# Edge tiles gathered once into a ring of 56 places, found by tables, in a graph layer with experts

### What does this kernel compute?

```python
h = layernorm(x) @ Wn.T + bn                       # one row of 256 for each node
e = edge_attr @ We.T + be                          # 128 numbers for each edge
a = leaky_relu(sum((h[src] + e) * attn, -1), 0.01) # one score for each edge
a = exp(a - segment_max(a, dst)[dst])
a = a / (segment_sum(a, dst)[dst] + 1e-16)
x = x + relu(segment_sum(h[src] * a, dst))
x = x + experts(layernorm(x))
```

### What was edited?

Each edge tile is gathered once, in its own order, into one ring of 56 places. GpSimd works in groups of seven tiles, and a table of the last step of each group tells when a group's places are free. Each step finds its place in the ring, its dot product and its node tile by tables that are loaded into registers on TensorE and VectorE. The first stage no longer gathers the sources by steps and writes the new tables. The loads of the chunk tables and of most edge rows are issued on ScalarE's queue, and the scoring runs two steps later in a chunk.

```diff
+        self.group, self.ring = 7, 8
+        self.slots_in = self.group * self.ring
+        self.groups = self.dot_chunks * CHUNK_STEPS // self.group
...
-        rows = [sb(f"gathered{i}", [P, G, W]) for i in range(3)]
+        rows = sb("gathered", [P, z.slots_in * W])
+        scores_of = rows[:, W - 1:z.slots_in * W]
...
         def _(pool):
-            def group(chunks):
-                for i, n, c in chunks:
...
-                    for g in range(G):
-                        if g % 4 == 0:
-                            if not early(c, 3):
-                                pool.wait_ge(step_summed, (c - 3) * G + g + 4)
...
-                        pool.indirect_dma_start(rows[i][:, g, 0:W], None, D["table"][:, :],
-                                                bass.IndirectOffsetOnAxis(of(g), 0)).then_inc(gathered[i], 16)
+            def pairs(n):
+                for k in range(4):
+                    q = 4 * n + k
+                    for h in range(2):
+                        if not early(q, 4):
+                            pool.wait_ge(space, 2 * q + h - 7)
...
+                        if not early(q, 1):
+                            pool.wait_ge(gathered[h], 16 * GT * q)
+                        for u in range(GT):
+                            at = (2 * k + h) * GT + u
...
+                            pool.indirect_dma_start(rows[:, at * W:(at + 1) * W], None, D["table"][:, :],
+                                                    bass.IndirectOffsetOnAxis(of, 0)).then_inc(gathered[h], 16)
...
         def _(sp):
+                    for h in range(2):
+                        sp.wait_ge(step_summed, sp.value_load(turns[0:1, ds(m + 2 * k + h, 1)], min_val=1, max_val=z.table))
+                        sp.sem_inc(space, 1)
...
         def _(v):
-                    for g in range(g0, g1):
-                        if ahead:
-                            edge_dots(*ahead, g, g + 1)
-                        op = nc.vector.tensor_copy(aligned[:, g:g + 1], dots[:, ds(columns[g], 1)])
...
-                    nc.vector.tensor_tensor(raw[:], rows[i][:, :, W - 1], aligned[:], ALU.add).then_inc(raw_ready, 1)
+                        for h in range(2):
+                            v.wait_ge(gathered[h], v.value_load(table[0:1, 3 * G + h:3 * G + h + 1], min_val=16 * GT,
+                                                                max_val=16 * GT * NQ))
...
+                    v.load(quarter[0:4], table[0:1, G + at:G + at + 4])
+                    v.load(quarter[4:8], table[0:1, 2 * G + at:2 * G + at + 4])
+                    for g in range(4):
+                        column = v.snap(quarter[g], min_val=0, max_val=LEAD + z.table - 1)
+                        slot = v.snap(quarter[4 + g], min_val=0, max_val=(z.slots_in - 1) * W)
+                        op = nc.vector.tensor_tensor(raw[:, at + g:at + g + 1], dots[:, ds(column, 1)],
+                                                     scores_of[:, ds(slot, 1)], ALU.add)
...
-                return quarters + [
-                    lambda: (raw_scores(), scores()), forward, backward, ends_forward, ends_backward,
-                    lambda: (open_segment(), open_rise()), lambda: (end_columns(), first_segments()), last_segments,
-                    centre, nothing, nothing, nothing]
+                return [
+                    lambda: dot_quarter(0), lambda: dot_quarter(1), lambda: (dot_quarter(2), raw_scores(0)),
+                    lambda: (dot_quarter(3), raw_scores(1)), lambda: (keep(), raw_scores(2)), lambda: raw_scores(3), scores,
+                    forward, backward, ends_forward, ends_backward, lambda: (open_segment(), open_rise()),
+                    lambda: (end_columns(), first_segments()), last_segments, centre, lambda: None]
...
-                v.load(regs, table[0:1, :])
-                return ([v.snap(r, min_val=0, max_val=(z.node_tiles - 1) * W) for r in regs[0:G]],
-                        [v.snap(r, min_val=0, max_val=LEAD + z.table - 1) for r in regs[G:]])
+                v.load(regs, table[0:1, 0:G])
+                return [v.snap(r, min_val=0, max_val=(z.node_tiles - 1) * W) for r in regs]
...
         def _(act):
+                        if with_tables and g == 5:
+                            act.wait_ge(step_added, c * G + 1)
...
+                            load_tables(act, (i + 2) % 3, c + 2)
+                        if with_edges and g in (8, 11):
+                            load_edges(act, c + 3, g // 11)
...
         def _(pe):
+            def load_slots(i, n):
...
+                pe.load(regs, offsets[3 if n is None else (i + 2) % 3][0:1, 2 * G:3 * G])
+                return [pe.snap(r, min_val=0, max_val=(z.slots_in - 1) * W) for r in regs]
...
-                nc.tensor.matmul(sums[g % RING][:, 0:S], onehot[:, g % RING, :], rows[i][:, g, 0:S],
+                nc.tensor.matmul(sums[g % RING][:, 0:S], onehot[:, g % RING, :], rows[:, ds(slots[g], S)],
...
+                    slots = load_slots(i, None if early(c, 1) else n)
                     for g in range(G):
-                        tile(i, c, g)
-                        if not last and g == 8:
+                        tile(i, c, g, slots)
+                        if not last and g == 10:
                             turn_scores(c + 1)
-                        if not last and g == 9:
+                        if not last and g == 11:
                             turn_ends(c + 1)
-                        if not last and g == 12:
+                        if not last and g == 14:
                             turn_back(c + 1)
```

More of the change, by code:

```diff
@@ L62, in __init__ @@
         self.table = self.step_blocks * P
+        self.group, self.ring = 7, 8
+        self.slots_in = self.group * self.ring
+        self.groups = self.dot_chunks * CHUNK_STEPS // self.group
+        assert self.groups * self.group == self.dot_chunks * CHUNK_STEPS and self.groups % self.ring == 0
+        assert self.chunks * CHUNK_STEPS == self.table
         self.pad_edges = self.table * P
@@ L93, in prepare @@
     pad_node = NT * P - 1
-    assert 0 < K - z.tiles <= P
+    assert 0 < K - z.tiles <= P and TL // P == B - 1
+    assert all(t * 1171 >> 16 == t // z.slots_in and t * 9363 >> 16 == t // z.group for t in range(K))
     with ExitStack() as ctx:
@@ L172, in _ @@
[L172 to L178 removed]
+            dst_rows, C = D["dst_rows"], K // CHUNK_STEPS
@@ L200, in _ @@
             for b in range(B):
-                d = rows[:, b, 0, :]
+                d = rows[:, b, :]
                 for m, at, differs in ((1, 0, ALU.is_gt), (2, P - 1, ALU.is_lt)):
@@ L332, in _ @@
             link(nc.vector.tensor_copy(rows[:], rows_i[:]))
-            d = rows[:, :, 0, :]
+            d = rows[:]
             nc.vector.tensor_copy(tail[:], d[:, :, P - 1])
@@ L495, in _ @@
             pe.wait_ge(near_ready, 1)
-            for m, one in enumerate((near_row, column)):
-                last = nc.tensor.transpose(psW[0][0:B, m * P:(m + 1) * P], one[:], T["ident"][:])
+            for m, one in enumerate((near_row, column, ring_row, tile_f)):
+                nc.tensor.transpose(psW[0][0:B, m * P:(m + 1) * P], one[:], T["ident"][:])
+            last = nc.tensor.transpose(psW[1][0:B, 0:P], turn_f[:], T["ident"][:])
             last.then_inc(near_turned, 1)
@@ L506, in _ @@
             pe.wait_ge(pos_ready, 1)
-            pe.wait_ge(offs_ready, 2)
-            for n, table in enumerate((starts, rows)):
+            for n, table in enumerate((starts, src_f)):
                 for q in range(ceil_div(B, 4)):
@@ L599, in edges @@
         ZC = z.experts * z.slots // (2 * ZP)
-        assert z.experts * z.slots == ZC * 2 * ZP and 3 + ZC < DC - 1
+        assert z.experts * z.slots == ZC * 2 * ZP and ZC % 4 == 0 and 1 + ZC // 4 < NQ // 4 - 1
         ZW = z.dim
@@ new lines, in load_edges @@
+        def load_edges(engine, c, half):
+            if not (early(c, 1)):
+                engine.wait_ge(half_dotted, 2 * c + half - 1)
+            at = c * G + half * H
+            if early(c, DC - 1) or not isinstance(c, int):
+                engine.dma_start(ea[half][:], edges_v[:, ds(at, H), :]).then_inc(ea_loaded[half], 16)
+            else:
+                full = min(H, z.tiles - 1 - at)
+                if full > 0:
+                    engine.dma_start(ea[half][:, 0:full, :], edges_v[:, at:at + full, :]).then_inc(ea_loaded[half], 16)
+                if 0 <= full < H:
+                    engine.dma_start(ea[half][0:z.last_edges, full, :], edge_attr[z.edges - z.last_edges:z.edges, :])\
+                      .then_inc(ea_loaded[half], 16)
@@ L683, in without_edges @@
-            def without_edges(chunks):
-                for chunk in chunks:
-                    indices(*chunk)
-                    chunk_masks(*chunk)
-            sp.dma_start(offsets_of(3), offs_v[:, :, 0:G]).then_inc(first_offsets, 16)
-            in_threes(sp, 0, 3, with_edges)
-            sp.wait_ge(zeros_set, 2)
-            in_threes(sp, 3, 6, with_zeros)
```

(75 more changed lines are left out.)

214 lines of the change are left out of this document (117 added, 97 removed).

### What did one profiled run look like?

One profiled execution on the slowest core, in us unless ns is written; L12 is line 12 of the kernel. 1 busy time (PEld: TensorE's weight loads), 2 busy tenths in 40 slices (PEclk: granted clock), 3 DMA queues, 4 the chain that ended last, 5 costly groups with the idle time before them and its releaser, 6 DMA issues. The chain is left out here.

```text
span 3237.4 us, 56761 instructions
## 1 busy us (share of the span) xinstructions
PE 2529.6 (78%) x9025; PEld 1725.8 (53%) x9025; DVE 2112.1 (65%) x9709; ACT 1912.2 (59%) x4950; POOL 1912.8 (59%) x1951
## 2 busy tenths in 40 slices
PE   6937777777777777777777677775895999999997
PEld 5724444434344434434444343442684888888886
DVE  6766666666666666666666666674794666666665
ACT  3646566566666566566566566675883555555554
POOL 4077777777777777777777777777272222222222
PEclk8967666677766677677666767777656999999999
DMA  6666666566666666666555555544484212222210
GB/s 196 198 191 172 171 171 171 162 181 171 171 168 171 168 171 171 172 171 175 150 158 158 157 158 159 159 123 119 144 270 115 61 49 52 71 59 69 73 32 15
DMA packets 439742, 459.05 MB, mean 142 GB/s; under 512 B 88524, under 2 KB 370179, under 8 KB 439487
## 3 DMA queue, kind: packets, MB, share of 16 engines
q0 software_dynamic: 109776, 244.14, 27.8%
q1 hardware_dynamic: 302731, 186.22, 20.2%
q10 hardware_dynamic: 26980, 26.23, 2.6%
HBM read 388.31 MB, written 76.38 MB: 144 GB/s over the span
## 5 line engine op out<-in xcount | busy, mean ns | idle before, releaser
L619 POOL DMA_INDIRECT gathered<-node_rows,chunk_src x1616 | 1546.7, 957 | 492.3 <-issue 440.8
L1019 PE MATMUL sums<-gathered,onehot 128*128 128x257 f32 x3328 | 1439.0, 563 | 455.7 <-DVE node_sums L870 205.3
L1019 PEld LDWEIGHTS sums<-gathered,onehot 128*128 128x128 f32 x3328 | 779.4, 268 | 930.4 <-issue 397.1
L949 ACT ACTIVATE onehot<-dist,prob,neg_prob 128x128 f32<-128x128 f32 x1664 | 805.8, 484 | 508.2 <-PE sums L1019 501.6
L870 DVE TENSOR_TENSOR node_sums<-sums,node_sums 128x257 f32 x1560 | 648.7, 416 | 71.1 <-DVE node_sums L870 33.9
L938 ACT ACTIVATE dist<-iota,neg_pos 128x128 f32<-128x128 f32 x1664 | 643.8, 387 | 8.2 <-issue 8.1
L1753 POOL DMA_INDIRECT out<-slot_out,slot_rows x128 | 182.7, 1428 | 595.8 <-DVE slot_out L1683 363.9
L718 DVE CUSTOM_DVE_ANT_0 edge_rows<-edge_rows,we_attn 128x128 f32<-128x128 f32 x1568 | 433.2, 281 | 6.6 <-DMA edge_rows<-in_edge_attr 6.6
L1630 DVE TENSOR_TENSOR h_low<-h_raw,h_high 128x492 fp32r<-128x492 f32 x256 | 169.9, 669 | 262.6 <-ACT h_high L1592 262.4
L867 DVE SCALAR_TENSOR_TENSOR node_sums<-node_sums,factor,sums 128x257 f32 x104 | 50.2, 483 | 414.4 <-PE sums L1019 231.0
L1589 ACT ACTIVATE h_raw<-exp_psH,b1s 128x492 f32<-128x492 f32 x256 | 174.0, 680 | 102.5 <-PE exp_psH L1524 92.7
(11 more groups left out here) (230 smaller groups left out, 3132.3 us busy)
## 6 DMA issues: line engine op xcount, KB each, us to landing
edge_rows<-in_edge_attr SPq DMA_DIRECT2D x195, 512.0 KB
gathered<-node_rows,chunk_src POOLq DMA_INDIRECT x1616
w_raw<-in_L_ffn_w SPq DMA_DIRECT2D x16, 1024.0 KB, 9.4
expert_rows<-zeros SPq DMA_DIRECT2D x64, 249.8 KB
slot_rows<-expert_rows SPq DMA_DIRECT2D x31, 499.7 KB
node_rows<-node_row ACTq DMA_DIRECT2D x13, 903.0 KB, 7.9
node_x<-in_x ACTq DMA_DIRECT2D x13, 896.0 KB, 7.0
out<-slot_row SPq DMA_DIRECT2D x13, 896.0 KB, 5.2
```

Source lines behind the costliest of these rows:

```text
L619: pool.indirect_dma_start(rows[i][:, g, 0:W], None, D["table"][:, :], bass.IndirectOffsetOnAxis(of(g), 0)).then_inc(gathered[i], 16)
L949: nc.scalar.activation(onehot[:, g % RING, :], dist[:, g % RING, :], ACT.Relu, scale=neg_prob[i][:, g:g + 1], bias=prob[i][:, g:g + 1]).th ...
L1019: nc.tensor.matmul(sums[g % RING][:, 0:S], onehot[:, g % RING, :], rows[i][:, g, 0:S], start=True, stop=True).then_inc(step_summed, 1)
```

### What were the times without the change?

| | |
|---|---|
| time, median of 3 runs | 3239.5 us (3236.66 to 3246.23) |
| profiled execution | 3239.16 us, span 3237.4 us |
| busy: TensorE / VectorE / ScalarE / GpSimd | 78% / 65% / 59% / 59% |
| TensorE clock, mean granted | 0.769 of full |
| gathers of GpSimd (line 619) | 1,616 + 48, mean 957 ns |
| DMA | 459.05 MB, mean 142 GB/s |

### What was expected?

VectorE's chain was taken to bound the edge stage, with GpSimd close behind. Terms of -1.2 + 1.7 + 0.3, about +0.8 us a chunk, gave +85 us over 104 chunks, less 20 us: 3,305 us, within 3,150 to 3,450.

### What happened to the run time?

Slower: a run takes 17.6% more time than it did.

| | before | after |
|---|---|---|
| time, median | 3240.6 us (3236.66 to 3246.23, 4 runs) | 3813.0 us (3807.86 to 3817.62, 4 runs) |
| ratio, 95% interval | | 1.1764 (1.1741 to 1.1788) |
| profiled execution | 3239.16 us, span 3237.4 us | 3817.62 us, span 3815.8 us |
| TensorE clock, mean granted | 0.769 | 0.700 |
| first to last chunk start of the edge stage | 205.9 to 2287.4 us | 209.6 to 2868.4 us |

The change costs 572.4 us. All of it lies in the edge stage, which grew from 2081.5 to 2658.8 us by the timeline; the stretches ahead of it and behind it kept their lengths within 4 us.

What follows compares the result with a forecast made beforehand.

Steps and rivals of the forecast that it cites:

- the start of the chunk: Ahead of each chunk VectorE loads 16 registers instead of 32, claimed to return up to 1.5 us, summed as -1.2 us.
- Dots that would cover half: Inside the chunk, 34 register loads on VectorE cost 3.4 us; dot products cover about half, leaving +1.7 us a chunk.
- The price of a load: VectorE's register loads were priced at roughly 0.1 us a register, from the 3.1 us gap ahead of a chunk.
- Sixteen copies become sixteen additions, no gain: In the chunk on VectorE, sixteen copies of 145 ns become sixteen one-column additions, claimed to bring no gain.
- ScalarE's issues: Five DMA issues a chunk on ScalarE, 0.4 to 0.6 us each, mostly during waits for TensorE; counted at +0.3 us.
- The gathers: On GpSimd in the edge stage, 1,664 gathers become 1,568, saving 120 us there, but VectorE's chain sets the end.
- The wait for gathers at the end of the stage: VectorE waits 31.3 us for gathers after the edge rows run out; about 20 us of it comes back.
- other side: VectorE's queue hides all loads in the chunk and 1.2 us a chunk is kept: about 3,125 us; faster 0.32.

### Why was the prediction wrong?

It foresaw a slower kernel, and for the right kind of reason, register loads inside the chunk; but it forecast 3,305 us, 65 us more than before, and 3,813 us was measured, 572 more. A chunk is 16 steps, and its sixteen scores are added in four quarters, behind two loads of gather counts and eight loads of four registers. The main cause of the outcome is these eight small register loads on VectorE in each chunk: without them, and with all else of the change in place, the kernel took 3324.3 us (1.026 of before). Taking out next the computed addresses of the sixteen additions left 3170.9 us. So, in this order of taking things out, 489 us are the eight loads with all that they drag behind them, 153 us the addresses, and the rest of the change is a gain of about 70 us: 489 + 153 - 70 = 572.

Added up by the medians of a chunk, in the terms of the prediction: idle time ahead of the additions 2.7 us, forecast 1.7; the additions' slower pace 1.6 us, forecast nothing; longer waits for TensorE's answers inside the chunk 0.7 us, forecast nothing; the start of the chunk +0.3 us, forecast -1.2. That is 5.3 us (worked out from the timelines), as measured, where +0.8 was forecast with 0.3 us for ScalarE.

**Dots that would cover half.** This is the step that failed most. The prediction put 3.4 us of loads into a chunk and only 1.7 us on the path, as the dot products would cover the other half. The 3.4 us were right: two loads of one register and eight of four take 3.4 us by their rows. But the loads do not stand alone. VectorE's sequencer, the part that hands the engine its instructions (rows DVEq in a trace), carries out loads, waits and the computing of addresses one after another, and from the first load of a quarter to its first addition it needed 5.5 us a chunk, summed over the four quarters (chunks 66 to 93). The engine had work queued for half of that and stood idle for 2.7 us; over the whole stage it is 329.4 us / 104 = 3.2 us a chunk. In the last chunks, which have no dots, the idle time is 3.7 us, so the dots covered about 1 us.

The chunk at 1236 us of the kernel after shows how. The first load begins at 1238.49 us, and the two count loads are over at 1239.57, before the last dot ends at 1239.74; the two loads of four registers behind them run until 1240.97 with nothing left in the queue. In the second quarter the loads run beside the dots and leave 0.14 us of idle time; the third and the fourth have no dots, and leave 0.68 and 0.50 us. All in all the eight loads of four registers were worth 489 / 104 = 4.7 us a chunk, where all ten had been counted at 1.7.

The Trainium skill, on the page "Advanced Engine Details and Errata", section "Sequencer Loop", says that the sequencer starts executing a control instruction itself and that other engine instructions can be read and queued meanwhile. For what was queued ahead of a load the trace agrees, as the dots ran beside the loads. For what stands behind a load no run shows it: there it was always a wait or an address, which the sequencer takes up itself, and no two rows of VectorE's sequencer overlap in the traces of the kernels before and after.

**The price of a load.** "Roughly 0.1 us a register" came from one gap of 3.1 us ahead of a chunk, divided by its 32 registers. The gap was read rightly. The profile names TensorE's product as its end, but that product was done at 1223.0 us and the addition came at 1225.27; between them ran VectorE's load of 32 registers, 2.1 us, and the work on these registers. As a rate for other loads it does not hold. The rows of the loads, with count, shortest, median and longest in ns, then first and last start; the kernel before, with 32 registers:

```profile
L885 DVEq TENSOR_LOAD <-chunk_offsets x105: 2097/2105/2400, 182.7 to 2284.6; - x105
```

The kernel after, with 16, 4 and 1:

```profile
L948 DVEq TENSOR_LOAD <-chunk_offsets x104: 1095/1100/2481, 206.2 to 2865.1; - x104
L806 DVEq TENSOR_LOAD <-chunk_offsets x416: 339/347/1903, 194.7 to 2854.1; - x139
L792 DVEq TENSOR_LOAD <-chunk_offsets x206: 304/309/1704, 211.9 to 2848.2; - x103
```

And the kernel after with its registers in fewer loads, with 8:

```profile
L911 DVEq TENSOR_LOAD <-chunk_offsets x208: 591/597/2511, 186.1 to 2689.0; - x104
```

So a load of one or four registers takes 0.31 or 0.35 us, and from there on a register adds about 0.063 us. That 34 registers at 0.1 us came to the 3.4 us that the ten loads took is luck. Where the loads were of one register, the rate failed: eight of them put into the kernel before cost 259 us, where it gives 8 x 0.1 x 104 = 83 us.

The Trainium skill, on the page "Runtime: NRT & Kernel Launch", section "Instruction fetch mechanics", gives about 200 ns per register for a load that fills registers from HBM, "even for bulk". The loads here read tables in SBUF, and 16 registers took 1.10 us and 32 took 2.10 us, about 69 and 66 ns each, so that price by the register does not hold for them; the measurement decides.

**Why eight loads cost 489 us and not 832 x 0.35 = 291.** One chunk near the end of the stage, without dots, took 23.20 us with the eight loads and 17.86 without. Of the 5.34 us, 3.2 lie in the four quarters themselves, 0.40 us a load: 2.45 us of idle time ahead of the additions, and 0.76 us as the additions follow one another faster where the sequencer has a lead. The other 2.2 us lie in two waits for TensorE later in the chunk, for the transposed scores (1.15 us against 0.52) and for the end columns (1.68 against none). TensorE's granted clock was 0.65 with the loads and 0.88 without, and the six product instructions ahead of the end columns took 2.93 us against 1.56. So the loads cost a second time: in the kernels without them TensorE has the higher clock, and its answers come sooner. (The clock was not changed by itself in any run.) In the middle of the stage the same is seen at 0.63 against 0.76, with 1.35 us of waiting for the end columns in a chunk against 0.37. The prediction had no term of this kind.

**"Sixteen copies become sixteen additions, no gain".** Also a failed step, since it compared busy times. In the kernel before a copy sits between two dots and adds 0.07 us to them (a dot at 1206.26, the next at 1206.55 where the dots of the kernel after follow one another every 0.21 us); in the kernel after four additions stand together behind their loads and take 0.67 us, 0.17 each. (0.17 - 0.07) x 16 = 1.6 us a chunk, worked out. The pace is that of the sequencer, whose row for the two addresses of each addition takes 0.10 us, one row ahead of every addition: with fixed columns one addition followed the other every 0.07 us, and with computed ones too, once the loads were gone and four dots stood ahead of them.

**The start of the chunk.** The prediction gave back 1.2 us there, as VectorE loads 16 registers and not 32. VectorE's load did shrink, from 2.1 to 1.1 us; but the last step went the other way, from 3.68 to 3.95 us. It now ends with TensorE's first product, and TensorE has a load of 16 registers of its own ahead of that product, 1.1 us. In a chunk at 2040 us VectorE was through with its load and its addresses at 2042.29 us; TensorE's product began at 2042.46, and the addition came at 2043.81. With TensorE's load moved ahead the step took 3.4 us and the kernel 48 us less.

**ScalarE's issues** were counted at 0.3 us a chunk, for five of them. With the two for edge rows left out, and their traffic with them, the kernel took 46 us less, 0.44 us a chunk. So the term was small, as foreseen, but more than counted; the other three issues were not taken out.

**The gathers.** That VectorE's chain set the pace, and that fewer gathers give little back by themselves, agrees with the trace: after the change GpSimd waits for free places (92.3 us of 800). Before the change, too, it was not idle for its issue alone, as the prediction had it: 20.7 of the 193.1 us of idle time ahead of its gathers, from 800 to 1600 us, were waits for TensorE's products. The wait for gathers at the end of the stage, 31.3 us, of which 20 were to come back, is gone: VectorE's sequencer passed its wait for gathers without delay in all 103 chunks. From 800 to 1600 us the profile names gathers for 18.1 of the 101.7 us ahead of the additions, but that time, too, is the sequencer's. The "other side" of the prediction, all loads hidden by the queue and 3,125 us, needs more work in the queue than the dots gave; a kernel without those loads and addresses did take 3170.9 us.

### What carries over to other kernels?

Add up what the engine's sequencer has to do at one place, loads, waits and addresses together, and lay the sum beside the work that is queued for the engine there: only so much is hidden. Here a load took 0.31 us for one register, 0.35 for four and 2.1 for 32, so 32 registers in one load are cheaper than in eight (8 x 0.35 = 2.8 us); the place of the loads mattered more than their number. Put small instructions with computed columns behind long ones: behind four dots they came every 0.07 us, in a row behind loads every 0.17 us, the pace at which their addresses are computed. A price that is worked out by dividing one gap needs a second gap with another count before it carries a sum.

### What did the runs show of the hardware?

- Register loads take longer while zeros are being written from SBUF to HBM on SyncE's queue. Of the 1,462 loads on VectorE, TensorE and SyncE in the kernel after, 116 took over 0.15 us more than the median of their line; 113 of these began within 4 us after such a write was issued, and none of the 619 loads that began later than 4 us after the last write was among them (worked out from the trace). In the kernel before with eight added loads, the four loads ahead of a group of copies left 2.43 us of idle time right after such a write was issued:

```profile
904.76 0.53 DVE L750 COPY aligned_dots<-dots 128x1 f32 x4 [0.79 <-issue]
...
905.57 0.28 SPq L680 DMA_DIRECT2D expert_rows<-zeros  x1
...
909.07 0.53 DVE L750 COPY aligned_dots<-dots 128x1 f32 x4 [2.43 <-issue]
```

  and 0.69 us later in the same run, where these writes are over:

```profile
1819.37 0.53 DVE L750 COPY aligned_dots<-dots 128x1 f32 x4 [0.79 <-issue]
...
1821.93 0.53 DVE L750 COPY aligned_dots<-dots 128x1 f32 x4 [0.69 <-issue]
```

  By chunk, the kernel after takes 26.47 us in chunks 3 to 56, with the writes, and 25.59 in chunks 66 to 92, without; the kernel before, with one load a chunk on VectorE, takes 20.39 and 20.38. That the write itself is what slows the loads was not tried alone.
- In the last chunks, without dots, one step shows the loads with least to cover them. Four copies of the kernel before, with addresses loaded long before, take 0.32 us and wait for nothing; the additions of the kernel after wait 2.25 us for two counts and two loads of four registers, and 0.5 us at each later quarter. First the kernel before, then the kernel after:

```profile
2223.98 0.32 DVE L742 COPY aligned_dots<-dots 128x1 f32 x4
2224.30 0.43 DVE L870 TENSOR_TENSOR node_sums<-sums,node_sums 128x257 f32 x1
```

```profile
2710.37 0.68 DVE L811 TENSOR_TENSOR raw_score<-dots,gathered 128x1 f32 x4 [2.25 <-issue]
2711.11 0.43 DVE L932 TENSOR_TENSOR node_sums<-sums,node_sums 128x257 f32 x1
2712.05 0.67 DVE L811 TENSOR_TENSOR raw_score<-dots,gathered 128x1 f32 x4 [0.51 <-issue]
```

- TensorE's granted clock moved with loads on another engine. From 1500 to 1900 us it was 0.69 in the kernel before, 0.63 after, 0.76 without the quarter loads, and 0.83 with fixed columns as well; a mean of its two levels, 1.2 and 2.4 GHz. With the clock went the wait for the end columns: 1.28, 1.35, 0.37 and 0.06 us a chunk. The 1.2 us between the first and the last, times 104, are 127 us, more than the whole gain of 70 us that the rest of the change shows; so that gain may come by way of the clock. Why the new order of the work runs at a higher clock than the old was not tested.
